# The second cross-attention of a two-layer Perceiver block, rearranged on every engine

### What does this kernel compute?

```python
def _L1_xattn_ref(x, context, Wq, Wk, Wv, Wo, q_norm_w, k_norm_w):
    ...
    q = (x @ Wq.T).reshape(B, T, H, D).transpose(0, 2, 1, 3)
    k = (context @ Wk.T).reshape(B, S, H, D).transpose(0, 2, 1, 3)
    v = (context @ Wv.T).reshape(B, S, H, D).transpose(0, 2, 1, 3)
    q = rms_norm(q, q_norm_w)
    k = rms_norm(k, k_norm_w)
    ...
    q = apply_rope(q, q_cos, q_sin)
    k = apply_rope(k, k_cos, k_sin)
    scale = D ** (-0.5)
    attn = jnp.einsum('bhtd,bhsd->bhts', q, k) * scale
    attn = jax.nn.softmax(attn, axis=-1)
    out = jnp.einsum('bhts,bhsd->bhtd', attn, v)
    out = out.transpose(0, 2, 1, 3).reshape(B, T, C)
    return out @ Wo.T
...
x = x + _L1_xattn_ref(_layernorm(x, axis=-1), ctx_1024, ...)
```

### What was edited?

- The inverse roots of the keys' norms are taken once for four batches (before: for two), and keys run 8 slots ahead (before: 6).
- The merge of the two head halves is one multiplication. The even and the odd heads stay apart in `attended`, and the output product uses output weights masked for each (`wo_pair`). The last key's value enters through its own product with the output weights (`vwo`), made once.
- The reciprocal row sums go into the matmul as they are, in place of `share`.
- GpSimd rotates both halves of a batch's keys with four instructions (before: eight).
- ScalarE copies the raw keys out of PSUM (before: VectorE).
- Each engine has an order of its own for this part (`second_slot`); TensorE begins with the scores and ends with the weighing.

The first cross-attention keeps its steps. The diff, cut:

```diff
     c[:, C_PAIR:C_PAIR + 2] = (p[:, None] // HD % 2 == np.arange(2)[None]) * HD ** -0.5
+    c[:, C_EVEN:C_EVEN + 2] = (p[:, None] // HD % 2 == np.arange(2)[None])
+    c[:, C_TOKB:C_TOKB + P] = p[:, None] == np.arange(P)[None] // T
...
...
-        attended = [ar.take(KC, P) for _ in range(2)]
+        attended = [ar.take(KC, 2, P) for _ in range(2)]
...
-        KEYS_AHEAD = (2, 6)
-        DIFF_AHEAD = (2, 5)
-        SUMS_AHEAD, NORM_AHEAD, ROPE_AHEAD, TURN_AHEAD = 5, 4, 3, 2
+        KEYS_AHEAD = (2, 8)
+        DIFF_AHEAD = (2, 7)
+        SUMS_AHEAD, NORM_AHEAD, ROPE_AHEAD, TURN_AHEAD = 7, 3, 3, 2
         EARLY = 3
...
+                def last_outputs():
+                    for b in range(4):
+                        for t in range(2):
+                            n = 2 * b + t
+                            for c in range(KC):
+                                ins = mm(bank[b][0:QB, t * D:t * D + D], vlast[l][:, c, QB * n:QB * n + QB], wo[l][:, c, :],
+                                         start=(c == 0), stop=(c == KC - 1))
+                        ins.then_inc(q["vww"], 1)
...
                     pe.wait_ge(q["vc"], KW2 * b + KW2)
-                    pe.wait_ge(q["share"], b + 1)
+                    pe.wait_ge(q["share" if l == 0 else "recip"], b + 1)
                     after(pe, q["outc"], b)
                     if j == 1:
...
                     for i in range(4):
-                        ins = mm(bank[5][32 * i:32 * i + 32, P:2 * P], share[j % 2][:, i, :], ident, start=True, stop=True)
+                        part = share[j % 2][:, i, :] if l == 0 else rcp[j % 2][:, i:i + 1].to_broadcast([P, 32])
+                        ins = mm(bank[5][32 * i:32 * i + 32, P:2 * P], part, ident, start=True, stop=True)
                     ins.then_inc(q["pvw"], 1)
...
                     pe.wait_ge(q["outc"], QB * n + QB + (1 if not isinstance(n, int) or n + 1 < NT else 0))
                     for c in range(KC):
-                        ins = mm(bank[5][:, 0:D], attended[k][:, c, :], wo[l][:, c, :], start=(c == 0), stop=(c == KC - 1))
+                        for e in range(2 if l == 1 else 0):
+                            mm(bank[5][:, 0:D], attended[k][:, c, e, :], wo_pair[:, c, e, :], start=(c == 0 and e == 0), stop=False)
+                        if l == 0:
+                            ins = mm(bank[5][:, 0:D], attended[k][:, c, 0, :], wo[0][:, c, :], start=(c == 0), stop=(c == KC - 1))
+                    if l == 1:
+                        ins = mm(bank[5][:, 0:D], const[0:QB, C_TOKB:C_TOKB + P],
+                                 vwo.rearrange("j n d -> j (n d)")[:, bass.ds(n * D, D)], start=False, stop=True)
                     ins.then_inc(q["ow"], 1)
+                def second_slot(n, k, j, it):
+                    scores(n, k, j, it)
+                    turn_keys(n, k, j, it, 0)
+                    turn_keys(n, k, j, it, 1)
+                    turns(n, k, j, it, 0)
+                    keys(n, k, j, it, 0)
+                    turns(n, k, j, it, 1)
+                    if there(n):
+                        project(n, k, j)
+                    keys(n, k, j, it, 1)
+                    values(n, k, j, it, 0)
+                    values(n, k, j, it, 1)
+                    weigh(n, k, j, it)
...
-                    if l == 1 or not there(n2):
+                    if not there(n2):
                         return
                     b2 = batch(n2, j2)
                     act.wait_ge(q["kw"], KW2 * b2 + w + 1)
+                    if l == 1:
+                        after(act, q["kn"], b2 - 2 * QB + 1)
+                        A(kraw[k2][j2][:, w, :], bank[6 + w][:, 0:D], copy).then_inc(q["kc"], 1)
+                        return
...
+                def second_slot(n, k, j, it):
+                    turned_keys(n, k, j, it, 0)
+                    turned(n, k, j, it)
+                    turned_keys(n, k, j, it, 1)
+                    squares(n, k, j, it)
+                    keys(n, k, j, it, 0)
+                    keys(n, k, j, it, 1)
+                    exps(n, k, j, it, 0)
+                    exps(n, k, j, it, 1)
+                    values(n, k, j, it, 0)
+                    values(n, k, j, it, 1)
+                    shared(n, k, j, it)
...
+                    for b in range(4):
+                        act.wait_ge(q["vww"], b + 1)
+                        A(vwo[:, 2 * b:2 * b + 2, :], bank[b][0:QB, :].rearrange("j (n d) -> j n d", d=D), copy)\
+                            .then_inc(q["vwc"], 1)
...
                     dve.wait_ge(q["probs"], 4 * b + 4)
+                    if l == 1:
+                        after(dve, q["pvw"], b - 1)
+                        V.reciprocal(rcp[p], rowsum[p]).then_inc(q["recip"], 1)
+                        return
                     V.reciprocal(rcp[p], rowsum[p]).then_inc(q["recip"], 1)
                     dve.wait_ge(q["recip"], b + 1)
                     after(dve, q["pvw"], b - 1)
@@ -1422,12 +1483,17 @@
                     dve.wait_ge(q["partc"], b + 1)
                     if j == 0:
                         after(dve, q["ow"], n - 1)
+                    if l == 1:
+                        V.tensor_tensor(attended[k][:, :, :, T * j:T * j + T],
+                                        bank[5][:, 0:P].rearrange("p (c e q) -> p c e q", c=KC, e=2),
+                                        parts_of.rearrange("p (c e q) -> p c e q", c=KC, e=2), ALU.mult).then_inc(q["outc"], 1)
+                        return
...
-                    n2, k2, j2, pair = ahead(n, k, j, it, KEYS_AHEAD[l])
-                    if l == 0 or not there(n2):
+                def sums(n, k, j, it):
+                    n2, k2, j2, pair = ahead(n, k, j, it, SUMS_AHEAD)
+                    if not there(n2):
                         return
                     b2 = batch(n2, j2)
-                    dve.wait_ge(q["kw"], KW2 * b2 + w + 1)
-                    V.tensor_copy(kraw[j2][:, w, :], bank[6 + w][:, 0:D]).then_inc(q["kc"], 1)
...
+                    dve.wait_ge(q["sq"], b2 + 1)
+                    if j2 == 0:
+                        after(dve, q["root"], ROOT_STEPS * n2)
+                    V.tensor_reduce(kss[:, KW2 * j2:KW2 * j2 + KW2, :].rearrange("p w h -> p (w h)"),
+                                    ksq[j2 % 2].rearrange("p w (h d) -> p (w h) d", d=HD), AX_X, ALU.add).then_inc(q["ss"], 1)
+                    if j2 < QB - 1:
+                        return
+                    dve.wait_ge(q["ss"], b2 + 1)
+                    after(dve, q["kn"], QB * n2)
+                    step = iter(range(1, ROOT_STEPS + 1))
+                    def rooted(ins):
+                        ins.then_inc(q["root"], 1)
+                        dve.wait_ge(q["root"], ROOT_STEPS * n2 + next(step))
+                    flat = lambda v: v.rearrange("p t h -> p (t h)")
+                    inv_root(flat(kr), flat(kss), QB * KW2 * NH, rooted)
+                def norm(n, k, j, it):
                     n2, k2, j2, pair = ahead(n, k, j, it, NORM_AHEAD)
-                    if there(n2):
-                        b2 = batch(n2, j2)
-                        after(dve, q["krope"], KW2 * (b2 - 1))
-                        dve.wait_ge(q["kc"], KW2 * b2 + KW2)
-                        V.tensor_tensor(kn[j2 % 2].rearrange("p w (h d) -> p (w h) d", d=HD),
-                                        kraw[j2].rearrange("p w (h d) -> p (w h) d", d=HD),
-                                        kr[:, j2 % 2 * KW2:j2 % 2 * KW2 + KW2, :].rearrange("p w h -> p (w h)").unsqueeze(2)
-                                        .to_broadcast([P, KW2 * NH, HD]), ALU.mult).then_inc(q["kn"], 1)
+                    if not there(n2):
+                        return
+                    b2 = batch(n2, j2)
+                    after(dve, q["krope"], b2 - 1)
+                    dve.wait_ge(q["kc"], KW2 * b2 + KW2)
+                    V.tensor_tensor(kn[j2 % 2].rearrange("p w (h d) -> p (w h) d", d=HD),
+                                    kraw[k2][j2].rearrange("p w (h d) -> p (w h) d", d=HD),
+                                    kr[:, KW2 * j2:KW2 * j2 + KW2, :].rearrange("p w h -> p (w h)").unsqueeze(2)
+                                    .to_broadcast([P, KW2 * NH, HD]), ALU.mult).then_inc(q["kn"], 1)
...
+                def second_slot(n, k, j, it):
+                    n0, k0, j0, _ = ahead(n, k, j, it, -1)
+                    norm(n, k, j, it)
+                    if there(n0):
+                        merge(n0, k0, j0)
+                    maxima(n, k, j, it, 0)
+                    shares(n, k, j, it)
+                    maxima(n, k, j, it, 1)
+                    if j == 1 and there(n) and not (isinstance(n, int) and n == 0):
+                        added(n - 1)
+                    turned(n, k, j, it)
+                    sums(n, k, j, it)
...
-                def rope(dst, src, r, table, sem_name, base):
-                    h3 = lambda v: v.rearrange("p (h d) -> p h d", d=HD)
```

(109 more changed lines are left out.)

29 lines of the change are left out of this document (16 added, 13 removed).

### Where does the old version spend its time?

How to read it: one execution, slowest core, us unless ns; L and a number is a source line. 1 busy time by engine, 2 the same in 40 slices (tenths; PEclk the granted TensorE clock), 3 DMA queues, 4 the chain that set the end, 5 groups by cost and what they waited for, 6 DMA issues and landing times.

```text
span 1213.3 us, 24253 instructions
## 1 busy us (share of the span) xinstructions
PE 946.6 (78%) x8634; PEld 747.8 (62%) x8634; DVE 581.1 (48%) x1758; ACT 454.8 (37%) x1306; POOL 338.9 (28%) x502
## 2 busy tenths in 40 slices
PE   5899999979786399999814788888887663399980
PEld 3677777744664199999703556656555553399980
DVE  4556556530564201111276688788886563022222
ACT  3566666633222033333202465555555551011000
POOL 3211112001100500000262577666863241300004
PEclk9899999989797599999957799999998885699995
DMA  8111116000000678888310011111000001689953
GB/s 259 37 37 37 36 35 235 2 1 0 1 1 1 234 300 321 330 332 326 121 39 35 1 37 36 37 37 35 0 2 1 2 2 55 244 305 333 336 190 104
DMA packets 50562, 135.76 MB, mean 112 GB/s; under 512 B 16168, under 2 KB 37552, under 8 KB 44464
## 3 DMA queue, kind: packets, MB, share of 16 engines
q1 hardware_dynamic: 47408, 126.28, 29.1%
q0 software_dynamic: 3072, 8.39, 2.1%
HBM read 117.35 MB, written 17.30 MB: 111 GB/s over the span
## 4 chain that ended last, share of the span: by engine, by line
PE 59%; DVE 22%; issue 8%; POOL 3%; ACT 2%; SPq 2%; DMA 1%; another core or an unknown queue 1%; DVEq 0%; POOLq 0%; ACTq 0%
PE lower L998 14%; PE upper L1007 10%; PE upper L619 7%; PE upper L587 5%; PE upper L655 3%; PE lower L641 2%; PE upper L672 2%; PE upper L780 2%; PE upper L689 2%; DVE arena L1417 2%; DVE arena L1389 1%; DVE arena L1453 1%; POOL xslot L1941 1%; PE upper L957 1%; DVE x L1785 1%
## 5 line engine op out<-in xcount | busy, mean ns | idle before, releaser
L998 PEld LDWEIGHTS lower<-arena 128*128 128x128 f32 x1472 | 175.1, 195 | 6.1 <-DVE arena L1751 3.9
L998 PE MATMUL lower<-arena 128*128 128x128 f32 x1472 | 176.0, 279 | 2.6 <-DVE arena L1751 2.6
L619 PE MATMUL upper<-wkv,arena 128*128 128x256 f32 x512 | 141.3, 400 | 12.0 <-ACT arena L1098 6.8
L1007 PE MATMUL upper<-arena 128*128 128x256 f32 x552 | 126.4, 379 | 0.0
L1947 POOL DMA_INDIRECT arena<-yslot,slot x32 | 30.8, 962 | 323.4 <-DMA yslot<-arena 314.3
L619 PEld LDWEIGHTS upper<-wkv,arena 128*128 128x128 f32 x512 | 91.0, 193 | 34.8 <-issue 12.4
L1007 PEld LDWEIGHTS upper<-arena 128*128 128x128 f32 x552 | 101.5, 190 | 12.0
L1312 ACT ACTIVATE arena<-lower,arena 128x128 f32<-128x128 f32 x184 | 52.4, 370 | 106.4 <-PE lower L998 106.4
L1123 ACT ACTIVATE arena<-lower,arena 128x257 f32<-128x257 f32 x128 | 59.6, 475 | 61.0 <-DVE arena L1395 61.0
L1851 POOL TENSOR_TENSOR arena<-arena 128x512 f32<-128x512 f32 x64 | 70.6, 1114 | 36.1 <-ACT klast L1176 20.7
L655 PE MATMUL upper<-const,arena 128*128 128x128 f32 x512 | 78.0, 275 | 1.7 <-ACT arena L1133 1.4
(11 more groups left out here) (231 smaller groups left out, 1727.6 us busy)
## 6 DMA issues: line engine op xcount, KB each, us to landing
arena<-in_ew_dram SPq DMA_DIRECT2D x23, 2048.0 KB, 7.1
arena<-in_ew_dram SPq DMA_DIRECT2D x23, 1536.0 KB, 6.1
arena<-in_ctxT_dram SPq DMA_DIRECT2D x16, 1028.0 KB, 5.2
xslot<-zero SPq DMA_DIRECT2D x2, 2944.0 KB, 15.2
arena<-xslot SPq DMA_DIRECT2D x46, 128.0 KB, 5.8
yslot<-arena SPq DMA_DIRECT2D x46, 128.0 KB, 6.1
const<-in_const_dram SPq DMA_DIRECT2D x1, 1151.0 KB, 7.6
x<-in_x_dram SPq DMA_DIRECT2D x1, 1024.0 KB, 5.7
```

The lines of the kernel that those rows point to most:

```text
L619: ins = mm(bank[6 + w][:, 0:D], dctx[k2][:, c, j2, w * P:w * P + P], wkv[l][:, c, D:2 * D], start=(c == 0), stop=(c == KC - 1))
L998: ins = mm(bank[1 + half][:, i * P:i * P + P], ew[k][:, at:at + P], exT[k % 2][:, c, :], start=(c == 0), stop=(c == KC - 1))
L1007: ins = mm(bank[4 + k % 2][:, 0:D], eh[k % 2][:, i, :], ew[k][:, at:at + D], start=(i == 0), stop=(i == nh - 1))
```

### How long did it take before?

| what | value |
|---|---|
| time, median of 3 runs | 1205.26 us (1203.36 to 1205.91) |
| the profiled execution's own time | 1215.15 us |
| its span | 1213.3 us |
| TensorE busy, whole span | 946.6 us (78%) |
| VectorE busy, whole span | 581.1 us (48%) |
| ScalarE busy, whole span | 454.8 us (37%) |
| GpSimd busy, whole span | 338.9 us (28%) |
| chain that ended last, whole span, by engine | PE 59%, DVE 22%, issue 8%, POOL 3% |

### What was predicted before the run?

The prediction took VectorE and TensorE waiting for each other in turn as the bound, then TensorE at about 7.7 us a slot. Savings of 16 us in full slots and 10 us in slots without keys gave 1205 - 26 = 1179 us, range 1163 to 1196.

### Did it help?

Run time went down by 3.4%.

The changed kernel takes 1164.82 us (median of 4 runs, 1159.52 to 1166.48) against 1205.39 us before (4 runs, 1203.36 to 1205.91). The ratio is 0.9659, with a 95% interval from 0.9626 to 0.9692: 40.6 us less. The profiled executions are 1215.15 us (span 1213.3) and 1165.52 us (span 1163.7); that of before lies 10 us above its median, so the traces are compared slot by slot and not by their spans.

The account below looks back on a forecast made before the run.

Parts of the forecast that it names:

- VectorE and TensorE waited for each other in turn: Second cross-attention slots: a chain of waits takes 8.55 us a slot, with TensorE busy 7.29 and VectorE 7.16 us.
- VectorE's remaining work: Second cross-attention: VectorE loses 2.5 to 3 us of work a slot, leaving about 4.3 us, and no longer limits.
- TensorE becomes the limit: Full slots of the second cross-attention: TensorE limits at about 7.7 us, a slot lasting 7.9 us with some remaining waits.
- 0.4 us for three more matmuls of the output product: TensorE gains three output-product matmuls per four batches, adding 0.4 us a slot.
- What the prediction gave to the new order: Slots without keys: scores first and weighing last bring 6.5 us a slot in place of 7.7 us.
- Slots without keys at 6.5 us: Second cross-attention slots without keys: 7.7 us falls to 6.5 us, eight such slots in place of six, 10 us saved.
- The last values' products with the output weights: These products fall under VectorE's query preparation, so they cost little; no size given.
- The rival: ScalarE's key copies precede the exponentials: slots become 9 us, 0.45 us more in 32, about 1219 us; slower overall 0.07.
- the 5.6 us forecast: Second cross-attention: ScalarE takes two key copies at about 0.386 us each, going from 4.8 to near 5.6 us a slot.
- 24 full slots: Second cross-attention slots with keys to project: 0.65 us saved in each of 24, 16 us.

### Why was the prediction right, and which term was mis-sized?

The main cause of the 40.6 us (1205.39 to 1164.82, ratio 0.9659): in the full slots of the second cross-attention (a slot is the work on one batch, and a full one also projects the keys of a later batch) TensorE now runs nearly without a gap, and that takes both halves of the change together, the lighter VectorE and the new slot orders. Twenty full slots of the kernel before, then of the changed kernel (columns: window, its us, then us busy and instructions of TensorE, its weight loads, VectorE, ScalarE and GpSimd, TensorE's granted clock, DMA share, GB/s):

```profile
728.75:901.47 172.72, 145.87 (x1701) 104.90 (x1701) 142.92 (x371) 95.19 (x300) 122.47 (x211) 0.98 0.08 26
716.51:859.07 142.56, 140.40 (x1718) 106.95 (x1718) 93.86 (x211) 98.15 (x336) 106.41 (x130) 1.00 0.07 23
```

From one batch's first score matmul to the next one's, four slots shrink from 34.18 to 28.62 us. VectorE's lighter work with the former slot orders took 1189.57 us, the new orders with VectorE's former work 1211.12 us, slower than before; only together they give 1164.82 us. The longer lookahead and the joined rotation on GpSimd were in both of these runs.

- **That VectorE and TensorE waited for each other in turn, and that taking work off VectorE ends this: right.** With the former orders put back and VectorE's work light, the slot that comes with a chain of inverse roots fell from 8.67 to 7.16 us, and VectorE was busy 36.36 of 64.23 us in eight slots, 57%, where it was busy 56.81 of 68.45 us, 83%. The prediction sized VectorE's remaining work at 4.3 us a slot; it is 37.99 / 8 = 4.7 us.
- **That TensorE becomes the limit: right. That its limit is 7.7 us and a slot 7.9 us: wrong, and this is the mis-sized term.** The prediction took TensorE's busy time of before, 7.29 us a slot, as a floor and added 0.4 us for three more matmuls of the output product. The 0.4 us were right: from start to start five such matmuls take 776.18 - 773.63 = 2.55 us and the two of before 799.81 - 798.84 = 0.97 us, once in four slots. The floor was not: over twenty slots a slot lasted 142.56 / 20 = 7.13 us with TensorE busy 7.02 us of it, with the added matmuls in it. Eight slots with the former order of TensorE and ScalarE put back show TensorE busy 60.52 of 63.67 us, and the changed order runs the same instructions in 57.37 us. So busy time, which was 95% there, left room: the records of short pieces reach past the start of the next piece. 0.7 us of each ordinary slot (one without a root and without the output product) are the key transposes (0.91 to 0.49 us from start to start) and the value products (2.02 to 1.82 us), which lie together now. The Trainium skill's page "Perfetto Trace Analysis", § Identifying the Most-Contended Engine, says that the busy share of matmuls is not a good measure of how near TensorE is to its roofline, and names the FLOP utilization and the busy share of weight loads instead. The trace agrees as far as the weight loads go: they were busy 43.46 of 63.67 us, 68%, in the former order and 43.67 of 57.37 us, 76%, in the changed one.
- **What the prediction gave to the new order: too little.** It counted the order only for the slots without keys. The former order of TensorE and ScalarE (and of one small copy on GpSimd) put back alone costs 22.8 us (1187.57 us), VectorE's former order alone 5.8 us (1170.61 us). An ordinary slot lasted 7.10 to 7.19 us before and 7.16 us with the lighter VectorE in the former orders, so there the order was the limit and not VectorE. The 7.9 us a slot that the prediction forecast is what the lighter VectorE gives with the former orders: 32.13 / 4 = 8.03 us, with TensorE busy 60.53 / 8 = 7.57 us a slot.
- **Slots without keys at 6.5 us: right.** Late slots take three times 5.52 us and once 8.83 us, 6.35 us on average.
- **The last values' products with the output weights cost little: right.** They are 7.1 us of matmuls (32 instructions) beside VectorE's preparation of the queries, and the stretch from the experts' last matmul to the first scores did not grow (84.9 to 79.3 us). A run without these products, with ScalarE copying the keys as in the change, has 81.1 us there, no less than the changed kernel.
- **The rival, ScalarE's key copies delay the exponentials and a slot becomes 9 us: did not happen.** With the copies put back on VectorE alone the kernel took 1171.94 us, 7 us more. In the changed kernel TensorE's score matmuls sat idle 0.2 us in 140 us, and ScalarE is busy 39.86 / 8 = 5.0 us a slot, less than the 5.6 us forecast.
- **The sum.** Forecast 1179 us, range 1163 to 1196; measured 1164.82 us, at its low end. Of the 26 us forecast, 16 us were to come from 24 full slots, 0.65 us each, by the lighter VectorE, and 10 us from the slots without keys. A full slot gave 5.56 / 4 = 1.4 us, 24 of them about 33 us. That the sum still fell inside the range is owed to its width: the lighter VectorE, with the longer lookahead and the joined rotation, by itself gives 13.6 us (1203.13 to 1189.57 us), and adding the new orders another 24.8 us (1189.57 to 1164.82 us), most of which the prediction left out.

What stays open: what the longer lookahead and the joined rotation do by themselves, since every run kept them. The joined rotation has longer instructions on GpSimd, and some VectorE instructions took longer in the run with VectorE's former work, so a part of that run's loss may be the rotation's. The profiled execution of before was 10 us above its median, and where these 10 us lie is not known. The shorter stretch ahead of the first scores is read from single traces, but all eight point one way: 79.3 to 81.7 us in the five with the key copies on ScalarE, 84.3 to 87.5 us in the three with them on VectorE.

### What carries over to other kernels?

When two engines stop each other in turn, lighten the one and reorder the other together, and expect either alone to bring little or to lose: here 0.9896 and 1.0071 alone, 0.9659 together. To find the floor of an engine, add up its instructions as they run packed (start to start in a timeline) and not its busy time, which holds the ends of many short pieces. In the order of an in-order engine, put between a product and the next use of its PSUM bank enough other work for the bank to be emptied: two key transposes right behind the products whose banks they take need 0.91 us here, with other work between 0.49 us.

### What was not expected of the hardware?

A small VectorE operation can take four times its time while GpSimd works. In the kernel before, the first step of a chain of inverse roots (L1495, 64 elements a partition) has a median of 197 ns, and in some slots 0.80 to 0.88 us. Timeline of before, VectorE:

```profile
827.08 0.86 DVE L1495 TENSOR_SCALAR root_v<-arena 128x64 f32<-128x64 f32 x1
827.98 0.66 DVE L1496 TENSOR_SCALAR root_y<-root_v 128x64 int32<-128x64 int32 x1
```

and GpSimd in the same time:

```profile
826.85 1.04 POOL L1851 TENSOR_TENSOR arena<-arena 128x512 f32<-128x512 f32 x1
827.83 0.19 POOL L1840 COPY arena<-klast 128x2 f32 x1
827.97 0.61 POOL L1857 TENSOR_TENSOR arena<-qT,const 128x256 f32<-128x256 f32 x1
```

Both ends fall within 0.1 us of the end of a GpSimd operation: 827.94 after 827.89, 828.64 after 828.58. The Trainium skill's page "SBUF — State Buffer", § Who interferes with whom, says that VectorE's `tensor_scalar` can need the port pair that it shares with GpSimd, and that the one that comes later then waits for the whole instruction; these lines agree. So fewer root steps also mean fewer chances of this wait; no run here takes it apart.

TensorE's granted clock stood at 1.00, its upper level of 2.4 GHz, in twenty full slots of the changed kernel, and averaged 0.96 and 0.95 in the eight slots shown of the two runs with VectorE's former roots, share and merge. Waiting alone did not always bring it down: in the eight slots shown of the kernel before TensorE waited too, and the clock was 1.00. In the second of the two runs, the one with the copies on ScalarE, the fall can be seen in a slot with the output product. TensorE waited 2.02 us for the merge, and from 852.02 to 855.45 us, right behind the wait, the granted clock was 0.55 and then 0.50, the lower level of 1.2 GHz. The two groups of four 128x256 instructions in that stretch took 1.72 and 1.71 us from start to start; in the upper level such groups take 0.97 and 0.96 us. By an estimate from these four numbers the clock cost this slot of 11.26 us about 1.5 us.
